# One set in four of each batch tile's later part split over all six column chunks, with its DMA share signed ahead of the rest

## The diff under test

- In each tile, the sets 13, 17, 21, 25 and 29 (second of their block; 40 sets in all) have no plain chunk: all six chunks are split. VectorE still makes three and a half chunks of `low`, the DMAs two and a half in place of one and a half.
- From a tile's 8th set on (192 sets), ScalarE makes its columns of `high` in two instructions, those of the DMAs' share (`make_middle_high`) ahead of those of VectorE's; for odd sets nearly an iteration ahead. The accumulating DMA waits for the first of them alone.
- VectorE's own chunk of `high` for odd sets is made ahead of a `remainder` instead of behind it.
- The products of the first four sets are formed in two halves each (only set 0 before).
- The tower's w1 and w2 are loaded at the end, into buffers of embeddings and fields that have come free, in place of sets 16 to 25; the sum and scaling of w1 move there too. GpSimd issues gathers ahead of `set_columns`.

```diff
+        w1_home = [(BLOCKS - FINAL_LAG - 3 + k) % EMB_RING for k in range(3)]
+        w2_home = (BLOCKS - FINAL_LAG - 2) % FIELD_RING
...
         def formed(s):
-            return s + 2
+            return s + 1 + min(s + 1, BSETS)
...
+        def plain_chunks(s):
+            return 6 if s < WHOLE else (0 if s % BSETS == 1 and s % TSETS >= 3 * BSETS else 1)
 
         def by_dve(s):
-            return SPLIT - 2 * CHUNK + (CHUNK // 2 if s % TSETS >= 2 * BSETS else 0)
+            first = CHUNK * plain_chunks(s)
+            return slice(first, first + 3 * CHUNK + (CHUNK // 2 if s % TSETS >= 2 * BSETS else 0))
+
+        def by_dma(s):
+            return slice(by_dve(s).stop, 2 * HALF)
+
+        def by_act(s):
+            if early(s):
+                return by_dve(s), slice(by_dve(s).stop, END)
+            return slice(by_dve(s).start, END), None
+
+        def early(s):
+            return s % TSETS >= 2 * BSETS
...
+            for k in range(3):
+                sp.wait_ge(final_filled, BLOCKS - FINAL_LAG - 3 + k + 1)
+                sp.dma_start(w1[k], w_top1[P * k:P * (k + 1), :]).then_inc(tower_loaded, 16)
+            sp.wait_ge(final_multiplied, BLOCKS - FINAL_LAG)
+            sp.dma_start(w2, w_top2.rearrange("(k p) n -> p k n", p=P)).then_inc(tower_loaded, 16)
...
                 pool.wait_ge(end_high_made, split(s))
-                pool.wait_ge(high_made, split(s))
+                if early(s):
+                    pool.wait_ge(middle_high_made, middles(s))
+                else:
+                    pool.wait_ge(high_made, split(s))
...
-                parts = 2 if s == 0 else 1
+                parts = 2 if n == 0 else 1
...
                 if e + 3 < SETS:
                     product(e + 3)
+                    end_high(e + 3)
                 if e + 2 < SETS:
                     remainder(e + 2)
...
-                if e + 3 < SETS:
-                    end_high(e + 3)
...
+            dve.wait_ge(tower_loaded, 16 * TOWER_PARTS)
+            nc.vector.tensor_tensor(w1[0], w1[0], w1[2], ALU.add).then_inc(w1_summed, 1)
+            nc.vector.tensor_scalar(w1[1], w1[1], 100.0, None, ALU.mult).then_inc(w1_summed, 1)
...
+            def make_middle_high(s):
+                act.wait_ge(product_ready, formed(s))
+                if s >= SPLIT_RING + WHOLE:
+                    act.wait_ge(main_done, 2 * (s - SPLIT_RING) + 2)
+                part = by_act(s)[1]
+                nc.scalar.activation(high[:, s % SPLIT_RING, part], x[:, s % X_RING, part],
+                                     ACT.Copy, scale=-1.0).then_inc(middle_high_made, 1)
...
                 if 0 < e < SETS - 2:
+                    if early(e + 2):
+                        make_middle_high(e + 2)
                     make_high(e + 2)
...
-                relu("A", e + 1)
                 if e == 0:
                     make_high(2)
+                relu("A", e + 1)
+                if e + 3 < SETS and early(e + 3):
+                    make_middle_high(e + 3)
...
-                whole = 3 if s < WHOLE else 1
+                whole = min(3, plain_chunks(s))
...
+                first = by_dma(s).start // CHUNK - 3
                 for c in range(3):
-                    if c == 1:
+                    if c == first:
+                        if early(s):
+                            pe.wait_ge(middle_high_made, middles(s))
                         pe.wait_ge(end_high_made, split(s))
                     high_passes(s, 3 + c, main_psum[:, at + c, 0:CHUNK])
                 for c in range(3):
-                    if c == 1:
+                    if c == first:
                         pe.wait_ge(end_made[s % SPLIT_RING], 16 * split_uses(s))
                     last = low_pass(s, 3 + c, main_psum[:, at + c, 0:CHUNK])
```

More of the change, by code:

```diff
@@ L41, in dlrm_tower_kernel @@
     CHUNK = HALF // 3
-    PLAIN = CHUNK
-    SPLIT = 2 * HALF - PLAIN
-    BY_ACT = SPLIT - CHUNK
+    END = 2 * HALF - CHUNK
     X_RING, SPLIT_RING, FM_RING = 3, 3, 3
@@ L56, in dlrm_tower_kernel @@
     DIAG_PARTS = TSETS // DIAG_PART
-    TOWER_PARTS, FIRST_LOAD = 10, 16
+    TOWER_PARTS = 7
     AHEAD = 9
@@ L73, in dlrm_tower_kernel @@
         x = sb("x", [P, X_RING, 2 * HALF])
-        high = sb("high", [P, SPLIT_RING, SPLIT], fp32r)
-        low = sb("low", [P, SPLIT_RING, SPLIT], fp32r)
+        high = sb("high", [P, SPLIT_RING, 2 * HALF], fp32r)
+        low = sb("low", [P, SPLIT_RING, 2 * HALF], fp32r)
         fm = sb("fm", [P, FM_RING, 2 * HALF])
@@ L91, in dlrm_tower_kernel @@
         attn_bias = sb("attn_bias", [P, 1])
-        w1 = sb("w1", [P, 3, HIDDEN1])
-        w2 = sb("w2", [P, HIDDEN1 // P, HIDDEN2])
         w3 = sb("w3", [P, HIDDEN2 // P])
@@ L100, in dlrm_tower_kernel @@
         last_result = sb("last_result", [1, P])
+        w1_home = [(BLOCKS - FINAL_LAG - 3 + k) % EMB_RING for k in range(3)]
+        w2_home = (BLOCKS - FINAL_LAG - 2) % FIELD_RING
+        w1 = [emb[:, place, :, :].rearrange("p m n -> p (m n)") for place in w1_home]
+        w2 = fields[:, w2_home:w2_home + 2, :, :].rearrange("p a b w -> p (a b w)")[
+            :, 0:HIDDEN1 // P * HIDDEN2].rearrange("p (k n) -> p k n", k=HIDDEN1 // P)
         x_flat = x[:, :, :].rearrange("p s n -> p (s n)")
@@ L135, in dlrm_tower_kernel @@
         low_made = sem("low_made")
+        middle_high_made = sem("middle_high_made")
         end_high_made = sem("end_high_made")
@@ L216, in formed, with middles @@
         def formed(s):
-            return s + 2
+            return s + 1 + min(s + 1, BSETS)
         def split(s):
             return s - WHOLE + 1
+        def plain_chunks(s):
+            return 6 if s < WHOLE else (0 if s % BSETS == 1 and s % TSETS >= 3 * BSETS else 1)
         def by_dve(s):
-            return SPLIT - 2 * CHUNK + (CHUNK // 2 if s % TSETS >= 2 * BSETS else 0)
+            first = CHUNK * plain_chunks(s)
[8 more added lines that the diff above has]
+            return s % TSETS >= 2 * BSETS
+        def middles(s):
+            return len([n for n in range(WHOLE, s + 1) if early(n)])
         def split_uses(s):
@@ L257, in copy_end @@
                     sp.wait_ge(main_done, 2 * (s - SPLIT_RING) + 2)
-                sp.dma_start(low[:, s % SPLIT_RING, by_dve(s):SPLIT].bitcast(fp32),
-                             x[:, s % X_RING, PLAIN + by_dve(s):2 * HALF]).then_inc(end_copied[s % SPLIT_RING], 16)
+                sp.dma_start(low[:, s % SPLIT_RING, by_dma(s)].bitcast(fp32),
+                             x[:, s % X_RING, by_dma(s)]).then_inc(end_copied[s % SPLIT_RING], 16)
             def fill_diag(T, part):
@@ L269, in fill_diag @@
                                      diag_filled[part % 2], 16)
[L271 to L281, removed]
             for s in range(WHOLE, SETS):
@@ L285, in _ @@
                 T, t = s // TSETS - 1, s % TSETS
-                if T < 0 and 0 <= s - FIRST_LOAD < TOWER_PARTS:
-                    load_tower(s - FIRST_LOAD)
                 if T >= 0 and t == 7:
@@ L291, in _ @@
                     fill_diag(T, t // DIAG_PART)
+            for to, source in ((w3, w_top3), (b1, b_top1), (b2, b_top2)):
+                sp.dma_start(to[:, :], source).then_inc(tower_loaded, 16)
+            for k in range(3):
[3 more added lines that the diff above has]
+            sp.dma_start(w2, w_top2.rearrange("(k p) n -> p k n", p=P)).then_inc(tower_loaded, 16)
             flat = out.rearrange("b o -> o b")
@@ L333, in end_remainder @@
                 pool.wait_ge(end_high_made, split(s))
-                pool.wait_ge(high_made, split(s))
-                nc.gpsimd.dma_start(out=low[:, s % SPLIT_RING, by_dve(s):SPLIT].bitcast(fp32),
-                                    in_=high[:, s % SPLIT_RING, by_dve(s):SPLIT].bitcast(fp32),
+                if early(s):
+                    pool.wait_ge(middle_high_made, middles(s))
+                else:
+                    pool.wait_ge(high_made, split(s))
+                nc.gpsimd.dma_start(out=low[:, s % SPLIT_RING, by_dma(s)].bitcast(fp32),
+                                    in_=high[:, s % SPLIT_RING, by_dma(s)].bitcast(fp32),
                                     accum_op=ALU.add).then_inc(end_made[s % SPLIT_RING], 16)
@@ L355, in _ @@
                 end_remainder(s)
-                if (s + 2) % BSETS == 0 and s + 2 < SETS:
-                    set_columns((s + 2) // BSETS)
                 for ahead in (2 * s + 4, 2 * s + 5) if 2 * s + 5 <= s + AHEAD else (s + AHEAD,):
@@ L364, in _ @@
                         gather_set(ahead, gathered[n % EMB_SEMS])
+                if (s + 2) % BSETS == 0 and s + 2 < SETS:
+                    set_columns((s + 2) // BSETS)
                 if s % TSETS == 2 * BSETS and s // TSETS + 1 < TILES:
@@ L397, in product @@
                         dve.wait_ge(low_made, split(s - X_RING))
+                        if early(s - X_RING):
+                            dve.wait_ge(middle_high_made, middles(s - X_RING))
```

(23 more changed lines are left out.)

## The program it belongs to

```python
e = stack([tbl_f[ids[:, f]] for f in range(33)], axis=1)        # 1024 x 33 x 128
row, col = np.triu_indices(33, k=1)                             # 528 pairs
inner = e[:, row] * e[:, col]
fm = relu(einsum('bpd,ad->bpa', inner, attn_W) + attn_b)
scores = einsum('ba,bpa->bp', gnn_feature, fm)
attn = softmax(scores, axis=1)
attn_output = einsum('bp,bpd->bd', attn, inner) * 100.0
h = concatenate([gnn_feature, attn_output, gnn_feature], axis=1)
h = maximum(h @ W_top1 + b_top1, 0.0)                           # 384 -> 512
h = maximum(h @ W_top2 + b_top2, 0.0)                           # 512 -> 256
y = h @ W_top3                                                  # 256 -> 1
```

## Where the time went without the edit

| | |
|---|---|
| median of 3 runs | 1200.35 us (1199.85 to 1200.99) |
| the profiled execution, its own time | 1201.92 us |
| its span | 1200.1 us |
| granted TensorE clock, mean | 0.997 |
| DVE, ACT, POOL busy | 1121.4, 987.1, 824.4 us |
| DMA queue of the accumulating DMAs and gathers (q0) | 91.59 MB, 40.6% |
| DMA queue of the copies (q1) | 80.11 MB, 19.8% |

### Its profile

How to read it: one execution, slowest core, us unless ns; L and a number is a source line. 1 busy time by engine, 2 the same in 40 slices (tenths; PEclk the granted TensorE clock), 3 DMA queues, 4 the chain that set the end, 5 groups by cost and what they waited for, 6 DMA issues and landing times.

```text
span 1200.1 us, 24664 instructions
## 1 busy us (share of the span) xinstructions
PE 1188.6 (99%) x9378; PEld 945.8 (79%) x9378; DVE 1121.4 (93%) x952; ACT 987.1 (82%) x1049; POOL 824.4 (69%) x654
## 2 busy tenths in 40 slices
PE   8999999999999999999999999999999999999999
PEld 5877778887887887888777877887878878788866
DVE  6999999999999999999999999999999999999953
ACT  4888898888888888888888889888898888888864
POOL 8986868676687676877767776777767777577200
PEclk8999999999999999999999999999999999999999
DMA  4667577565765567566676566666576566766520
GB/s 111 168 155 167 147 181 160 137 147 146 170 154 140 136 163 167 142 142 145 161 162 146 131 144 168 154 150 143 137 178 154 138 139 151 173 142 147 134 46 1
DMA packets 114350, 173.26 MB, mean 144 GB/s; under 512 B 43701, under 2 KB 44474, under 8 KB 114234
## 3 DMA queue, kind: packets, MB, share of 16 engines
q0 software_dynamic: 45024, 91.59, 40.6%
q1 hardware_dynamic: 69066, 80.11, 19.8%
q10 hardware_dynamic: 144, 0.00, 0.0%
HBM read 19.34 MB, written 0.00 MB: 16 GB/s over the span
## 4 chain that ended last, share of the span: by engine, by line
PE 86%; DVE 4%; issue 3%; ACT 3%; DMA 2%; POOL 1%; DVEq 0%; POOLq 0%; ACTq 0%
PE scores_psum L748 18%; PE main_psum L686 17%; PE main_psum L691 15%; PE main_psum L687 15%; PE main_psum L699 12%; PE main_psum L764 4%; DVE x L409 2%; PE main_psum L845 2%; PE main_psum L778 2%; DMA low<-high 1%; POOL emb L304 1%; ACT high L565 1%; ACT fm L557 1%; ACT weights L598 1%; DVE low L423 0%
## 5 line engine op out<-in xcount | busy, mean ns | idle before, releaser
L557 ACT ACTIVATE fm<-main_psum,attn_bias 128x1056 f32<-128x1056 f32 x512 | 583.5, 1140 | 172.4 <-PE main_psum L691 169.7
L409 DVE TENSOR_TENSOR x<-fields 128x2112 f32<-128x2112 f32 (+1 forms) x257 | 601.2, 2340 | 2.8 <-ACT fields L581 2.4
L304 POOL DMA_INDIRECT emb<-table,index x256 | 514.8, 2011 | 67.8 <-issue 58.2
L686 PE MATMUL main_psum<-high,minus_w_high 128*128 128x352 f32 x1270 | 492.7, 389 | 1.2 <-ACT fm L557 0.6
L335 POOL DMA_DIRECT2D low<-high x254 | 239.2, 942 | 255.6 <-ACT high L565 199.2
L687 PE MATMUL main_psum<-high,minus_w_low 128*128 128x352 f32 x1270 | 410.1, 324 | 0.0
L423 DVE TENSOR_TENSOR low<-x,high 128x1232 fp32r<-128x1232 f32 (+1 forms) x254 | 353.9, 1393 | 22.9 <-ACT high L565 20.0
L565 ACT ACTIVATE high<-x 128x1408 fp32r<-128x1408 f32 x254 | 349.7, 1377 | 2.4 <-DVE x L409 2.4
L686 PEld LDWEIGHTS main_psum<-high,minus_w_high 128*128 128x128 f32 x1270 | 239.1, 188 | 85.4 <-ACT fm L557 29.4
L691 PE MATMUL main_psum<-low,attn_w_high 128*128 128x352 f32 x1270 | 289.3, 324 | 2.3 <-DMA low<-high 1.9
L687 PEld LDWEIGHTS main_psum<-high,minus_w_low 128*128 128x128 f32 x1270 | 239.8, 189 | 26.9
(11 more groups left out here) (69 smaller groups left out, 363.9 us busy)
## 6 DMA issues: line engine op xcount, KB each, us to landing
low<-x SPq DMA_DIRECT2D x192, 264.0 KB
low<-high POOLq DMA_DIRECT2D x192, 264.0 KB
low<-x SPq DMA_DIRECT2D x62, 352.0 KB
low<-high POOLq DMA_DIRECT2D x62, 352.0 KB
emb<-table,index POOLq DMA_INDIRECT x256, 2.6
diag<-normed_t SPq DMA_DIRECT2D x112, 33.0 KB
w<-w_top SPq DMA_DIRECT2D x3, 256.0 KB, 3.6
gnn<-gnn_t SPq DMA_DIRECT2D x1, 512.0 KB, 3.5
```

What stands on the lines that cost most here:

```text
L304: nc.gpsimd.indirect_dma_start(out=emb[:, n % EMB_RING, v, :], out_offset=None, in_=table, in_offset=bass.IndirectOffsetOnAxis(ap=index[:, ...
L409: nc.vector.tensor_tensor(to.rearrange("p (g k i) -> p g k i", g=rows, k=SHIFTS), left, right, ALU.mult).then_inc(product_ready, 1)
L557: nc.scalar.activation(fm[:, s % FM_RING, HALF * part:HALF * (part + 1)].rearrange("p (c n) -> p c n", c=3), main_psum[:, at:at + 3, 0:CHU ...
L686: nc.tensor.matmul(to, minus_w_high[:, :], h, start=True, stop=False)
```

## A guess before measuring

The prediction took TensorE to bound the kernel, busy 1188.6 us of 1200.1. It summed -6 (split sets) + 1 (stalls) + 0.5 (late tower loads) to about -4.5 us, or 1195.8 us, range 1191.0 to 1200.5.

## Timing with the edit

The kernel needs nearly the same time, 0.38% more.

The changed kernel takes 1205.4 us (median of 6 runs, 1203.65 to 1207.07) against 1200.64 us for the kernel before. The ratio is 1.0038, 95% interval 1.0028 to 1.0049: slower by some 4.8 us, where 4.5 us less was forecast. The profiled execution has a span of 1204.1 us, at a granted TensorE clock of 1.0.

The account below looks back on a forecast made before the run.

Parts of the forecast that it names:

- VectorE is off the path by its busy time: VectorE's few added halves were claimed to cost nothing, as it is busy 1121.4 us against TensorE's 1188.6.
- Each wholly split set gives 0.10 to 0.21 us: On TensorE, three passes (0.49 us) replace an odd set's plain chunk in 40 sets: 4.0 to 8.4 us saved.
- The 6 us taken: Gain on TensorE's stream taken for the 40 wholly split sets, from a range of 4.0 to 8.4 us.
- The larger DMAs cost 1 us of stalls: TensorE's remaining waits for DMAs carrying two and a half chunks instead of one and a half: 1 us.
- The rival in which they come late in half of the 40 sets: Longer transfers each stall TensorE roughly 1.1 us: 22 us lost against 6 gained, near 1216 us; slower overall had chance 0.11.
- The early columns pay for the longer transfer: Early `high` columns take away most of GpSimd's 199.2 us wait for ScalarE, offsetting the longer accumulating DMA.
- The late loads of the tower cost 0.5 us: Tower weights and w1's sum, moved to the end, may partly show behind the last set: 0.5 us.
- the sum: Forecast total for the whole kernel: -6 + 1 + 0.5, about -4.5 us.

## Review

### Why the prediction was wrong

**The main cause.** One line did it. `end_high` is VectorE's own chunk of `high`, a remainder its part of `low` for another set. The change moved `end_high` of odd sets straight behind the product whose columns it reads, ahead of a remainder and of the softmax's reciprocal. Done alone in the kernel before, that move takes 1205.7 us against 1200.9, as much as the whole measured loss; undone alone in the changed kernel, it takes 1197.7 us against 1205.4.

**Its mechanism.** An `end_high` right behind its own product starts 0.11 us after the product's end; a remainder of another set in that place starts 0.08 us before it (medians over the sets). This is new in every odd set. In most of a tile VectorE takes it up and nothing shows: the distances from scores to scores that lead to sets 16, 20, 24 and 28 are as before to 0.02 us. In the first third of a tile, with the last tile's softmax on VectorE too, there is less room: before the change VectorE is idle for some 0.25 us in two iterations (18 us) between the 4th and the 12th set, later in the tile for some 0.5 us.

In the iteration of the softmax the reciprocal comes 0.5 us later behind the product ahead of it (3.98 against 3.45 us in tile 3): 0.2 us are the later start of `end_high`, and the other 0.3 us that `end_high` itself now stands ahead of the reciprocal. No run tells the two apart. ScalarE's normalizing and the relus behind it come later, TensorE stands idle for a relu (0.28 us at 455.36 us in tile 3), and the way to the 4th set takes 0.5 us more.

VectorE stays behind TensorE for some iterations (the odd set's product starts 3.2 us after the scores at tile 3's 10th set, 2.6 before), so that the next accumulating DMA is late too: TensorE waits 0.36 us for it at 493.07 us, on the way to tile 3's 12th set. In the median this second wait needs also the new order of GpSimd's queue (gathers ahead of `set_columns`). That fits what the line costs: 7.7 us in the changed kernel, 4.8 us alone in the kernel before, and 4.4 us between the changed kernel with `set_columns` put back (1202.7 us) and the one with `end_high` put back too (1198.3 us, where w1's sum was moved as well).

The Trainium skill, in Perfetto Trace Analysis, section "DVE / Act Engine Instruction", says that the next instruction may begin to prefetch when the one ahead has finished executing, while the semaphore goes out only after its writes are acknowledged, which is where the profile ends it. The trace agrees: -0.08 us without a dependence, +0.11 us with one.

**"VectorE is off the path by its busy time."** This is the step that failed. The prediction named the added instructions and halves of VectorE, and put the engine off the path because it was busy for 1121 of 1200 us. It did not cost the moved line at all. 93% busy is an average: in a stretch where VectorE has almost no gap, an order that adds 0.2 us to a product's turn delays what others wait for. The chain's share on VectorE rose from 4 to 9%.

**"Each wholly split set gives 0.10 to 0.21 us."** The prediction took the plain chunk of an odd set at 0.70 us and that of an even set at 0.59. The trace has them the other way round: 0.59 us in odd sets, which are the ones that the change splits. So the gain is 0.59 - 0.49 = 0.10 us for each, and there was no upper bound of 0.21: the distance is 8.16 us against 8.26 without wholly split sets, 4 us for 40 of them. The lower bound held by luck: it took 0.11 us of these sets for a wait that stays, and there is none. The 6 us taken were too much, and less arrived. With `end_high` in its old place the wholly split sets were worth 1.8 us (1197.7 us with, 1199.5 without). In the changed kernel they were worth nothing that could be measured (1205.4 us with, 1205.6 without): the traces show 2.3 us less in tiles 1 to 7, and 1.2 us more in tile 0, where the first of these sets meets the 1.9 us wait, and 1.1 us more at the end.

**"The larger DMAs cost 1 us of stalls."** Not far off, beyond that one wait. With `end_high` in its old place TensorE's matmuls waited 3.0 us in all for the accumulating DMAs with wholly split sets and 2.0 us without. The rival in which they come late in half of the 40 sets did not happen: the iterations with these sets are the ones that got shorter.

**"The early columns pay for the longer transfer."** They did not visibly. GpSimd's wait of 199 us for ScalarE became one of 198 us for the copy of x. They were not run alone, so what they are worth is open.

**"The late loads of the tower cost 0.5 us."** Under-sized in the changed kernel. VectorE waits at the end for w2, which lands 7.7 us after its issue and 0.5 us before the last scores start; the last attention sums stand behind that wait. The tower's first matmul starts 3.6 us after the start of the last scores, before 1.9 us, and the end takes 1.3 us longer. But the cost hangs on when w2 lands: with the same late loads, `end_high` in its old place and no wholly split set, w2 lands 2.1 us before the last scores start and the end takes 41.4 us, as before the change.

**The start** was not in the sum at all. The changed kernel's first scores come 2.8 us earlier, and 1.2 us are left at the end of tile 0. With GpSimd's `set_columns` put back 3.9 us were left there; which piece gives the rest was not isolated.

Without the moved line the change would have come out near the forecast, at a ratio of 0.9967 where 0.9962 was forecast, but in part by luck: in the traces tile 0 is 1.7 us shorter, which the sum did not have, tiles 1 to 7 are 2.2 us shorter, where it had some 5, and the end is 0.4 us longer.

### What to carry to other kernels

When a change reorders an engine's queue, cost the order itself: look at what now stands directly behind its own producer, and at what others wait for and now stands one place further back. An independent instruction between producer and consumer saved 0.2 us here each time. Ask it of the stretch in which that engine has the smallest gaps, not of its average share; here one line in the queue of the second-busiest engine outweighed a real gain on the busiest. A bundle of edits is best split before it is judged: without that line the rest of this one is 0.33% faster than the kernel before. And when a cost is read off a chain of waits, tell from the program's order which set the line belongs to: 0.59 and 0.70 us were read right here and given to the wrong sets.

### What the runs showed of the hardware

- On VectorE an `end_high` that depends on the product directly ahead of it starts 0.11 us after that one's recorded end (254 places in the changed kernel), an independent remainder 0.08 us before it (127 places in the kernel before): 0.19 us between them, beside some 0.35 us that `end_high` itself takes.
- Three fp32r passes over 352 columns cost TensorE's stream 0.49 us, a plain fp32 matmul 0.59 us in odd sets (0.70 in even ones; why is open): splitting it saved 0.10 us in odd sets, though the split has one more pass than the two records of the plain one.
- An accumulating DMA from SBUF to SBUF took 3.8 us from issue to landing for 264 KB, 4.1 us for 352 KB and 4.7 us for 440 KB (medians in the changed kernel, over the third of them whose landing the trace has): two thirds more bytes for 0.9 us. With `end_high` in its old place they took 3.6, 4.1 and 4.5 us.
